# Expert weights: spread by DMA rows instead of TensorE products

**Profile.** How to read it: one execution, slowest core, us unless ns; L and a number is a source line. 1 busy time by engine, 2 the same in 40 slices (tenths; PEclk the granted TensorE clock), 3 DMA queues, 4 the chain that set the end, 5 groups by cost and what they waited for, 6 DMA issues and landing times. The chain is left out here.

```text
span 2155.1 us, 46430 instructions
## 1 busy us (share of the span) xinstructions
PE 1835.6 (85%) x18052; PEld 894.3 (41%) x18052; DVE 1638.0 (76%) x3581; ACT 1122.3 (52%) x2079; POOL 516.6 (24%) x432
## 2 busy tenths in 40 slices
PE   6777788999599999996899977777848999999957
PEld 2222264334155555552434322222523555555434
DVE  5899965556589999992655559999658999989645
ACT  5544323222267778885312264443432887778825
POOL 2798920000100000000100029988220000000012
PEclk9899999999689999998899989999876999999968
DMA  5433300000302222211000005433021222322110
GB/s 171 113 129 117 112 1 1 0 1 0 104 23 48 48 52 51 54 28 28 1 0 0 0 13 136 127 110 95 1 68 48 47 50 54 55 52 50 27 14 20
DMA packets 50934, 110.51 MB, mean 51 GB/s; under 512 B 14621, under 2 KB 18122, under 8 KB 49178
## 3 DMA queue, kind: packets, MB, share of 16 engines
q1 hardware_dynamic: 50426, 107.02, 20.1%
q10 hardware_dynamic: 288, 0.52, 0.1%
HBM read 89.02 MB, written 17.30 MB: 49 GB/s over the span
## 5 line engine op out<-in xcount | busy, mean ns | idle before, releaser
L1783 ACT ACTIVATE a1hd_probs<-a1hd_ps_k 128x512 f32<-128x512 f32 (+3 forms) x640 | 302.2, 542 | 118.3 <-PE a1hd_ps_k L1681 81.0
L1783 ACT ACTIVATE a0hd_probs<-a0hd_ps_k 128x512 f32<-128x512 f32 (+3 forms) x640 | 302.0, 541 | 117.0 <-PE a0hd_ps_k L1681 79.0
L1663 PE MATMUL a0hd_ps_q<-a0hd_k_op,a0hd_q_op 72*32 72x512 bf16 (+3 forms) x2560 | 269.2, 368 | 28.6 <-DMA a0hd_k_op<-a_k_parts 18.9
L1663 PE MATMUL a1hd_ps_q<-a1hd_k_op,a1hd_q_op 84*32 84x512 bf16 (+3 forms) x2560 | 268.6, 367 | 28.2 <-DMA a1hd_k_op<-in_alibi_k 19.0
L1741 DVE TENSOR_REDUCE a1hd_maxes<-a1hd_ps_q 128x1 f32<-128x512 f32 x384 | 252.1, 686 | 24.8 <-PE a1hd_ps_q L1663 21.5
L1741 DVE TENSOR_REDUCE a0hd_maxes<-a0hd_ps_q 128x1 f32<-128x512 f32 x384 | 252.3, 686 | 24.3 <-PE a0hd_ps_q L1663 20.9
L1677 PE MATMUL a0hd_ps_k<-a0hd_q_op,a0hd_k_op 75*32 75x512 bf16 (+3 forms) x2560 | 260.8, 352 | 6.8 <-ACT a0hd_probs L1783 4.5
L1677 PE MATMUL a1hd_ps_k<-a1hd_q_op,a1hd_k_op 87*32 87x512 bf16 (+3 forms) x2560 | 260.7, 351 | 6.7 <-ACT a1hd_probs L1783 3.9
L995 ACT ACTIVATE e_silu<-e_psg,all_me_b 128x512 f32<-128x512 f32 x128 | 87.8, 687 | 253.7 <-PE e_psg L917 253.6
L1101 DVE SCALAR_TENSOR_TENSOR e_mid<-e_psv,all_me_b,e_silu 128x512 f32<-128x512 f32 x128 | 95.8, 750 | 94.9 <-PE e_psv L919 90.8
L1699 PE MATMUL a1hd_ps_o<-a1hd_probs,a1hd_vh 128*32 128x512 f32 (+3 forms) x1376 | 159.1, 505 | 0.9 <-ACT a1hd_probs L1783 0.5
(11 more groups left out here) (307 smaller groups left out, 3243.6 us busy)
## 6 DMA issues: line engine op xcount, KB each, us to landing
m0sc_c_rows<-m_bc_rows SPq DMA_DIRECT2D x32, 512.0 KB, 3.6
m1sc_c_rows<-m_bc_rows SPq DMA_DIRECT2D x32, 512.0 KB, 4.0
m0sc_b_rows<-m_bc_rows SPq DMA_DIRECT2D x32, 256.0 KB, 4.2
a_oT<-a_outputs SPq DMA_DIRECT2D x32, 256.0 KB
m1sc_b_rows<-m_bc_rows SPq DMA_DIRECT2D x32, 256.0 KB, 4.5
a0hd_q_op<-a_q_parts SPq DMA_DIRECT2D x16, 288.0 KB
a0hd_k_op<-a_k_parts SPq DMA_DIRECT2D x16, 288.0 KB
a_outputs<-a0hd_o_sb SPq DMA_DIRECT2D x256, 18.0 KB
```

What stands on the lines that cost most here:

```text
L1663: last = pe.matmul(ps_q[32 * r:32 * r + 32, bank, 0:width], q_op[k % SLOT][0:NR, part(t, r)], k_op[k % SLOT][0:NR, kc * CH:kc * CH + width ...
L1783: act.activation(probs[:, n % PSLOT, 0:width], ps_k[:, n % KB, 0:width], ACT.Exp).then_inc(exp_done, 1)
```

**Old kernel.**

- time, median of 3 runs (lowest to highest): 2159.43 us (2159.21 to 2161.2)
- profiled execution: its own time, span: 2157.18 us, 2155.1 us
- TensorE (PE) busy: 1835.6 us, 85%
- VectorE (DVE) busy: 1638.0 us, 76%
- ScalarE (ACT) busy: 1122.3 us, 52%
- GpSimd (POOL) busy: 516.6 us, 24%
- granted TensorE clock, mean: 0.934
- window 425 to 460 us, inside e0: PE, DVE, ACT busy: 35.00, 19.75, 8.85 us; granted clock 1.00; DMA 0 GB/s

**Reference program.**

```python
gout = xt @ Wg.T
topv, topi = jax.lax.top_k(gout, K)                       # K = 2 of E = 8
w = jax.nn.softmax(topv, axis=-1)
comb = jnp.einsum('tke,tk->te', jax.nn.one_hot(topi, E, dtype=x.dtype), w)
g = jnp.einsum('th,efh->etf', xt, W1) + b1[:, None, :]    # H = 128, DFF = 256
v = jnp.einsum('th,efh->etf', xt, W2) + b2[:, None, :]
h = jax.nn.silu(g) * v
eo = jnp.einsum('etf,ehf->eth', h, W3) + b3[:, None, :]
out = jnp.einsum('eth,te->th', eo, comb)
```

**Patch.** The weights are turned as f32 (eight rows, comb_T), chunk by chunk, two chunks behind item 11 and two behind item 13. The sync engine stores each chunk's eight rows in DRAM. After all four stores are issued it loads, for each chunk and expert, one row of 512 weights broadcast to 128 partitions into a ring of four tiles, w_rows, which VectorE reads in place of psc. The splits, the spreading products and the selecting matrix are gone. The third bias is one f32 product.

```diff
-        comb3_T = m.sb("comb3_T", [SPL * NE, TOK], BF16)
-        b3_rest = m.sb("b3_rest", [SPL * NE, P])
-        b3_parts = m.sb("b3_parts", [SPL * NE, SPL, P], BF16)
+        comb_T = m.sb("comb_T", [NE, TOK])
+        w_rows = m.sb("w_rows", [P, WR, CH])          # WR = 4
...
             def add_b3(c):
-                for s in range(SPL):
-                    pe.matmul(pso[:, :], b3_parts[:, s, :], comb3_T[:, tokens(c)], start=False, stop=False,
-                              skip_group_check=True)
+                pe.matmul(pso[:, :], w["b3"][:, :], comb_T[:, tokens(c)], start=False, stop=False,
+                          skip_group_check=True)
...
-            def weight(c, e):
-                pe.matmul(psc[:, e % 2, :], g["sel_e"][:, e, :], comb3_T[:, tokens(c)], start=True,
-                          stop=True).then_inc(c_ready, 1)
+            def turn_weights(c):
+                if c >= 2:
+                    pe.wait_ge(comb_copied, c - 1)
+                for j in range(TPC):
+                    last = pe.transpose(psp[:, c % 2, tile(j)], is0[:, TPC * c + j, :], g["ident"][:, :])
+                last.then_inc(comb_turned, 1)
...
-                if k == 14:
-                    pe.wait_ge(parts_copied, 1)
-                    weight(0, 0)
-                if k == 13:
-                    pe.wait_ge(parts_ready, SPL)
-                    for i in range(NT):
-                        last = pe.transpose(psp[:, i // (NT // 2), tile(i % (NT // 2))], parts[:, i, :], g["ident_b"][:, :])
...
-            pe.wait_ge(parts_copied, 2)
-            weight(0, 1)
+                if k in (11, 13):
+                    if k == 11:
+                        pe.wait_ge(weights_ready, 1)
+                    for c in range(k - 11, k - 9):
+                        turn_weights(c)
             for e in range(NE - 1):
                 product(0, e)
-                if e + 2 < NE:
-                    weight(0, e + 2)
...
+                if k in (11, 13):
+                    for c in range(k - 11, k - 9):
+                        act.wait_ge(comb_turned, c + 1)
+                        act.activation(comb_T[:, chunk(c)], psp[:, c % 2, :], ACT.Copy).then_inc(comb_copied, 1)
...
             def make_hid(c, k, slot):
...
-                dve.wait_ge(c_ready, c * NE + (e + 1))
+                n = c * NE + e
+                dve.wait_ge(row_loaded[n % WR], 16 * (n // WR + 1))
...
-                dve.tensor_tensor(hid[:, k % SL, :], mid[:, slot, :], psc[:, e % 2, :], ALU.mult).then_inc(hid_made, 1)
+                dve.tensor_tensor(hid[:, k % SL, :], mid[:, slot, :], w_rows[:, n % WR, :], ALU.mult).then_inc(hid_made, 1)
...
+        @block.sync
+        def _(sp):
+            for c in range(NC):
+                sp.wait_ge(comb_copied, c + 1)
+                sp.dma_start(comb_dram[:, chunk(c)], comb_T[:, chunk(c)]).then_inc(comb_stored[c], 16)
+            for c in range(NC):
+                sp.wait_ge(comb_stored[c], 16)
+                for e in range(NE):
+                    n = c * NE + e
+                    if n >= WR:
+                        sp.wait_ge(hid_made, NEF * (n - WR + 1) + 1)
+                    sp.dma_start(w_rows[:, n % WR, :], comb_dram[e:e + 1, chunk(c)].broadcast_to([P, CH])).then_inc(row_loaded[n % WR], 16)
```

More of the change, by code:

```diff
@@ L831, in moe @@
         SL = 4
+        WR = 4
         xT = m.sb("xT", [P, TOK])
-        comb3_T = m.sb("comb3_T", [SPL * NE, TOK], BF16)
-        b3_rest = m.sb("b3_rest", [SPL * NE, P])
-        b3_parts = m.sb("b3_parts", [SPL * NE, SPL, P], BF16)
+        comb_T = m.sb("comb_T", [NE, TOK])
+        w_rows = m.sb("w_rows", [P, WR, CH])
         silu = m.sb("silu", [P, SL, CH])
@@ L849, in moe @@
         is1 = m.sb("is1", [P, NT, NE])
-        parts = m.sb("parts", [P, NT, SPL * NE], BF16)
         psg = m.ps("psg", [P, NEF, CH])
@@ L862, in moe @@
         pst = m.ps("pst", [P, CH])
-        with ExitStack() as early:
-            psp = Memory(nc, early, tag + "tp").ps("psp", [SPL * NE, 2, TOK // 2], BF16)
-        psc = m.ps("psc", [P, 2, CH])
+        psp = m.ps("psp", [NE, 2, CH])
         logits_ready = m.sem("logits_ready")
@@ L871, in moe @@
         weights_ready = m.sem("weights_ready")
[L872 to L875, removed]
+        comb_turned = m.sem("comb_turned")
+        comb_copied = m.sem("comb_copied")
+        comb_stored = [m.sem(f"comb_stored{c}") for c in range(NC)]
+        row_loaded = [m.sem(f"row_loaded{s}") for s in range(WR)]
+        comb_dram = nc.dram_tensor(tag + "_comb", (NE, TOK), F32, kind="Internal").ap()
         g_ready = m.sem("g_ready")
         v_ready = m.sem("v_ready")
-        c_ready = m.sem("c_ready")
         g_free = m.sem("g_free")
@@ L940, in tail @@
                 if more:
-                    weight(c + 1, 0)
                     item(c + 1, 0, 1)
@@ L948, in body @@
                     product(c, e - 1)
-                    weight(c, e)
                     item(c, e, 1)
@@ L965, in _ @@
                     last.then_inc(logits_ready, 1)
-                if k == 14:
-                    pe.wait_ge(parts_copied, 1)
-                    weight(0, 0)
-                if k == 13:
-                    pe.wait_ge(parts_ready, SPL)
-                    for i in range(NT):
-                        last = pe.transpose(psp[:, i // (NT // 2), tile(i % (NT // 2))], parts[:, i, :], g["ident_b"][:, :])
-                        if i % (NT // 2) == NT // 2 - 1:
-                            last.then_inc(parts_turned, 1)
-            pe.wait_ge(parts_copied, 2)
-            weight(0, 1)
+                if k in (11, 13):
[3 more added lines that the diff above has]
+                        turn_weights(c)
             for e in range(NE - 1):
                 product(0, e)
-                if e + 2 < NE:
-                    weight(0, e + 2)
-            pe.wait_ge(b3_chain, 4)
             tail(0, True)
@@ L1072, in put_weights @@
                 dve.tensor_tensor(is0[:, :, :], is0[:, :, :], is1[:, :, :], ALU.add).then_inc(weights_ready, 1)
[L1074 to L1095, removed]
             def make_mid(c, k, slot):
@@ L1167, in _ @@
             make_mid(0, 9, 9)
-            split_high()
             make_mid(0, 10, 10)
-            split_low()
             for k in range(11, K - 1):
@@ L1177, in _ @@
                 make_hid(0, k, k)
-                if k == K // 2:
-                    split_b3()
             tail(0, True)
@@ L1984 @@
 ATT1 = ["wq", "wk", "wv", "wo"]
-MOE = ["b1", "w1_T", "b2", "w2_T", "g_T", "w3_T", "b3_rows"]
+MOE = ["b1", "w1_T", "b2", "w2_T", "g_T", "w3_T", "b3"]
 CONST = ["ident", "minus_half"]
-CONST_LATE = ["ident_b", "ones_row", "ones_3", "sel", "sel_e", "iota", "mask_q", "mask_k", "sel_head"]
+CONST_LATE = ["ident_b", "ones_row", "ones_3", "sel", "iota", "mask_q", "mask_k", "sel_head"]
 def build(nc, dram, out):
@@ L2057, in constants @@
         sel[:, n, n] = 1
-    sel_e = np.zeros((SPL, NE, NE, P), np.float32)
-    for n in range(NE):
-        sel_e[:, n, n] = 1
     sel_head = np.zeros((HEADS, SB, SB, HEADS, DH), np.float32)
@@ L2082, in constants @@
         "c_sel": sel.reshape(SPL * 2 * NS, NS, P).astype(bf),
-        "c_sel_e": sel_e.reshape(SPL * NE, NE, P).astype(bf),
         "c_iota": np.tile(np.arange(NE, 0, -1, dtype=np.float32), (P, 1)),
@@ L2122, in layouts @@
         "me_w3_T": halves(a["W3"].transpose(2, 0, 1)).transpose(0, 2, 1, 3),
-        "me_b1": halves(a["b1"].T).transpose(0, 2, 1), "me_b2": halves(a["b2"].T).transpose(0, 2, 1), "me_b3_rows": np.tile(a["b3"], (SPL, 1)),
+        "me_b1": halves(a["b1"].T).transpose(0, 2, 1), "me_b2": halves(a["b2"].T).transpose(0, 2, 1), "me_b3": a["b3"],
     })
```

**Forecast.** TensorE was taken to pace both expert stages: 2159.4 us before, less 32.6 for 64 spreading products, plus 1.4 for f32 turns and 6 for first-row waits, gave 2134 us, range 2126 to 2146.

**Outcome.** Run time went down by 1.1%.

The changed kernel takes 2136.01 us (median of 4 runs, 2131.61 to 2138.01), before 2159.32 us beside it (4 runs, 2158.04 to 2161.2). The ratio is 0.9889, interval 0.9871 to 0.9906: 23.3 us, or 1.1%, faster. The profiled execution took 2137.04 us, its span is 2135.2 us, 19.9 less than before.

A forecast was written before the change was run, and what follows sets the result against it.

The forecast's parts named there:

- TensorE bounds the stage; one product costs 0.51 us with its changeover.: Both expert stages: TensorE sets the pace, 5.67 us an expert; removing 64 spreading products at 0.51 us gains 32.6 us.
- VectorE and ScalarE have room.: Expert stages: VectorE needs 2.9 us an expert, ScalarE 0.69, so time taken from TensorE comes off the end.
- A wait for the first row, 2.5 to 3.5 us in each stage.: Front of each expert stage: loads issued after all four stores delay the first third-layer product, some 6 us together.
- The ring of four rows holds afterwards: After the first row: first chunk asks 152 GB/s, later chunks one row per 5.2 us; queue moves 247 GB/s.
- The feared rows 4.2 us apart: First chunk: loads do not overlap, eight rows take 34 not 14 us, kernel ends near 2174; chance of slower 0.04.
- The f32 turns cost 0.7 us more in each stage.: Turning the weights as f32 on TensorE: perhaps 0.7 us more in each expert stage, 1.4 us in all.
- The third bias brings no gain.: Third bias on TensorE: three short bf16 products become one f32 product, counted as no gain.

The follow-up runs named there:

- e1: Not a run: the second of the kernel's two expert stages; its last three chunks take 127.0 us after the change in place of 138.5.

**Why the prediction was right.**

The forecast was 2134 us, from 2126 to 2146; 2136.01 was measured. The main cause is as it said: TensorE paces the expert stages and was rid of 64 spreading products. With products of the same size put back, of which nothing made use, the kernel took 2167.29 us, 31.3 more than the changed one for 60 products, 0.52 us each.

- *TensorE bounds the stage; one product costs 0.51 us with its changeover.* Right. A spreading product is recorded as 0.38 us long, but what it cost is the growth of the distance between its neighbours: an expert went from 5.67 to 5.15 us.
- *VectorE and ScalarE have room.* Right. VectorE had stood idle 58.3 us for the spreading products; that wait is gone and is worth nothing by itself, for with the products put back VectorE had no such wait and the time came back all the same. Its multiplication takes 691 ns from the loaded row, 687 from the spreading product's output.
- *A wait for the first row, 2.5 to 3.5 us in each stage.* The loads are issued only behind all four stores. Right in kind, and just under the lower edge: TensorE's gap is 2.4 us in each stage, 4.8 in both. The mechanism was shown: with the first chunk's loads issued ahead of the last two stores the gap vanished and the kernel took 2129.28 us.
- *The ring of four rows holds afterwards: a row every 1.72 us asks for 152 GB/s, and the queue moves 247.* Right for the later chunks, where an expert takes 5.15 us and VectorE waits for no row. In the first chunk it was close: the queue moved 131 to 183 GB/s there, not 247, and VectorE waited for rows nine more times, 4.1 us in both stages together. Of this 0.3 and 0.5 us at most came through to TensorE; that it was no more was not foreseen. The feared rows 4.2 us apart did not come: the third and fourth landed 1.5 us apart in the first stage and 1.75 in the second.
- *The f32 turns cost 0.7 us more in each stage.* Right in kind, a little high: 0.55 by the distance between their neighbours, two groups of 8 at 0.87 us each, against 1.19 for one group of 16 in bf16 before, of which 0.2 is the changeover.
- *The third bias brings no gain.* This term was mis-sized: taken as zero, it is a loss. One f32 product of 8 rows adds 1.25 us between its neighbours, three bf16 products of 24 rows 0.94; 0.31 us eight times is 2.5 us. With three bf16 products in place of the f32 one the distance between the neighbours fell from 2.97 to 2.66 us, by just that.

The sum with measured terms: 64 x 0.51 = 32.6 gained; 4.8 (first rows), 2.5 (bias), 1.1 (turns) and 0.8 (later rows of the first chunk) given back; 23.4 us net. The medians differ by 23.3; so close an agreement is chance, for the runs of the changed kernel alone spread by 6.4 us. The forecast was a gain of 25.2: 3.3 us that it left out (the bias, the later rows) stood against 1.5 that it charged too much (6 in place of 4.8 for the wait, 1.4 in place of 1.1 for the turns), so that it came within 2 us is in part luck. By place, all of the gain lies in the last three chunks of each stage, 11.5 us each.

**What to carry to other kernels.**

When an operation is moved off the engine that bounds a stage, count what it costs between its neighbours' starts, changeover included, not its recorded length. When a broadcast is moved to DMA, its latency can show once, at the front, as here: issue the first loads as soon as their own store has landed, and not behind stores that they do not need. Compare the rate at which rows are used with what the queue moves for such rows, not with its mean over other transfers. Do not count products or rows to compare f32 with bf16 on small contractions; read the distance between the neighbours.

**What the runs showed of the hardware.**

An f32 product of 8 rows by 512 columns took longer than one of 128 rows: the next product starts 1.05 us after it (471.72 to 472.77), against 0.86 for the full one. Why the small one is slower was not tried.

The DMA queue moved 131 to 155 GB/s for rows of 256 KB, each one row of 2 KB broadcast to 128 partitions, while its 16 engines were busy 97% of the time or more (1072.5 to 1080.5 us). Its mean over the kernel before, 247 GB/s when it runs, was no measure of that.

A changeover costs some 0.1 us on either side: around the f32 product of 8 rows the distances are 0.95 (470.77 to 471.72) and 0.97 us (472.77 to 473.74) in place of 0.86, around the 16 bf16 turns 0.95 and 0.97 too. The weight loads (PEld) show where it may come from. Between like products the load starts 0.42 us ahead of its product (454.04 for the one at 454.46); where the type alone changes (364.18) or the number of rows alone (471.72), it starts with it (views of the kernel after, before, and after):

```profile
454.04 0.19 PEld L911 LDWEIGHTS e_psg<-e_xT,all_me_w_T 128*128 128x128 f32 x1 [0.24 <-issue]
...
364.18 0.89 PEld L972 LDWEIGHTS e0tp_psp<-all_c_ident_b,e_parts 128*24 128x24 bf16 x16 [0.76 <-issue]
...
471.72 0.29 PEld L904 LDWEIGHTS e_pso<-e_comb_T,all_me_b 8*128 8x128 f32 x2 [0.76 <-issue]
```

The f32 turns, with the type and rows of their neighbours, had no such cost. So of a spreading product's 0.51 us 0.31 was its own (449.83 to 450.14 where it was put back) and 0.2 the changeover. That the late weight loads are the cause is not shown.

TensorE's clock rose later in e1 of the profiled execution after the change than in the one before. In the first 3 us of the stage, from the first turn of its input (e1ln_turned) on, the granted clock was 0.50 in both. Windows from there on (us, busy of PE, PEld, DVE, ACT, POOL, granted clock, DMA share, GB/s), before:

```profile
1044.70:1047.70 3.00, 3.00 (x13) 1.73 (x12) 0.66 (x1) 0.78 (x2) 0.00 (x0) 0.72 0.00 0
1047.70:1053.70 6.00, 6.00 (x34) 4.09 (x33) 3.83 (x16) 2.57 (x4) 1.01 (x1) 1.00 0.00 0
```

after:

```profile
1034.00:1037.00 3.00, 3.00 (x8) 1.45 (x6) 0.28 (x1) 0.77 (x2) 0.00 (x0) 0.50 0.00 0
1037.00:1040.00 3.00, 3.00 (x12) 2.48 (x12) 1.70 (x10) 0.60 (x1) 1.01 (x1) 0.50 0.00 0
1040.00:1043.00 3.00, 3.00 (x12) 1.54 (x11) 0.61 (x1) 0.69 (x1) 0.00 (x0) 0.65 0.00 0
```

The same work ran at the lower level, 1.2 GHz, for some 6 us longer; ahead of it TensorE had stood idle 3.8 us in both. From the first group of these input turns to the third it took 12.0 us after and 8.87 before: 3.1 us. In e0 the same stretch took 9.52 us after (332.92 to 342.44) and 8.91 before (331.65 to 340.56), the 0.6 us named above. In the three other kernels, which all load the rows, the stretch of e1 took 8.86 us (early row loads, with the same TensorE instructions as the changed kernel), 9.16 (spreading products put back) and 9.27 (three bf16 products). So the row loads alone do not bring it; it looks like a difference between executions, though one of each kernel was profiled. It may be part of why runs of one kernel lie some 6 us apart; that was not tried. A term of 2.5 us is therefore read from the timeline, not from run times.
